# Reordered Chebyshev steps: projection ahead of the prefix sums, transpose and output projection last, two result buffers

### What does this kernel compute?

```python
    # layer 1 (before): windowed attention, gate, x = x + s * g
    xn = _layernorm(x, axis=-1)
    # s: Chebyshev attention, B = 4, S = 1024, 16 heads of 8
    qkv = jnp.einsum('bsd,ed->bse', xn, W_in)
    xq = jnp.clip(q * inv_sqrt_d, -1.0 + EPS_CLAMP, 1.0 - EPS_CLAMP)
    xk = jnp.clip(k * inv_sqrt_d, -1.0 + EPS_CLAMP, 1.0 - EPS_CLAMP)
    Tq, Tk = _cheb(xq), _cheb(xk)
    kv_beta = jnp.cumsum(Tk * v[:, :, :, None, :], axis=2) * beta
    k_beta = jnp.cumsum(Tk.sum(axis=-1), axis=2) * beta
    num = (Tq * kv_beta).sum(axis=3)
    den = (Tq.sum(axis=-1) * k_beta).sum(axis=3)
    s = jnp.einsum('bsd,ed->bse', num / (den[..., None] + EPS_DEN), W_out)
    # g: top-2 mixture of experts, layernorm, silu
    for e in range(n_exp):
        cw = jnp.sum(jnp.where(topk_idx == e, topk_w, 0.0), axis=-1)
        y = jax.nn.gelu(flat @ w1[e].T + b1[e], approximate=False) @ w2[e].T + b2[e]
        out = out + y * cw[:, None]
    g = _silu(_layernorm(out + hidden_states, ln_w, ln_b))
    x = x + s * g
```

### What was edited?

PE, in step c: the projection of tile c + 2 moves from behind the prefix sums to the place ahead of the second up-projection, where the output projection of c - 1 stood; the transpose of result c - 1 moves from the head of the step to behind the fourth up-projection, and the output projection of c - 1 to the very end. ACT's copies move with them: the copy of the transposed result goes behind the fourth gelu pair, the value copy ahead of the second, the scaled copy of the output projection to the head of the next step. DVE alternates between two result buffers, `yn` and `sg`, and waits for the transpose of two tiles back. The semaphore counts are shifted to match.

```diff
--- before.py
+++ after.py
@@ -218,7 +218,7 @@
         shift = sb("shift", [P, 3])
         kv = sb("kv", [P, 2, ORD * SW])
         pr = sb("pr", [P, ORD, SW])
-        nd, oc, oct_ = yts[:, 0:SW], yn, ynt
+        nd, oc, oct_ = yts[:, 0:SW], [yn, sg], ynt
         dn = sb("dn", [P, 2, H])
         stats2 = sb("stats2", [P, B, 6])
         mv2 = sb("mv2", [P, 2, B, 2])
@@ -716,24 +716,25 @@
             polynomials(1)
             for c in range(NT):
                 i = c - LEAD
+                if c > 1:
+                    s1_copy(c - 2)
                 last_copy(c - 1)
-                if c:
-                    oc_copy(c - 1)
                 if i == -1:
                     rows_copy(0)
                 gelus(i + 1, 0)
                 y_copy(i - 1)
-                if c:
-                    s1_copy(c - 1)
-                gelus(i + 1, 1)
                 if c + 2 < NT:
                     v_copy(c + 2)
+                gelus(i + 1, 1)
                 gelus(i + 1, 2)
                 if c + 2 < NT:
                     polynomials(c + 2)
                 gelus(i + 1, 3)
+                if c:
+                    oc_copy(c - 1)
                 if i >= -1:
                     rows_copy(i + 2)
+            s1_copy(NT - 2)
             oc_copy(NT - 1)
             s1_copy(NT - 1)
 
@@ -940,7 +941,7 @@
 
                 after(pe, s_v_copied, c)
                 after(pe, s_clipped, c)
-                after(pe, s_s1_copied, c - 2)
+                after(pe, s_s1_copied, c - 3)
                 nc.tensor.matmul(p_ps[:, 0:3 * C], xn1t_all[:, c, :], w_in[:, :], start=True, stop=True).then_inc(s_projected2, 1)
 
             def sums(c):
@@ -954,10 +955,10 @@
             def transpose_out(c):
 
                 pe.wait_ge(s_outs, CHEB2 * (c + 1))
-                pe.wait_ge(s_v_copied, min(c + 3, NT))
-                pe.wait_ge(s_clipped, min(c + 3, NT))
+                pe.wait_ge(s_v_copied, min(c + 4, NT))
+                pe.wait_ge(s_clipped, min(c + 4, NT))
                 after(pe, s_s1_copied, c)
-                nc.tensor.transpose(o_ps, oc[:, :], eye_sb[:, :]).then_inc(s_oc_transposed, 1)
+                nc.tensor.transpose(o_ps, oc[c % 2][:, :], eye_sb[:, :]).then_inc(s_oc_transposed, 1)
 
             def project_out(c):
 
@@ -1014,23 +1015,23 @@
                 if i == -1:
                     pe.wait_ge(s_slots, 1)
                     transpose_rows(0)
-                if c:
-                    transpose_out(c - 1)
                 up(i + 1, 0)
                 down(i, 0)
-                if c:
-                    project_out(c - 1)
+                if c + 2 < NT:
+                    project(c + 2)
                 up(i + 1, 1)
                 down(i, 1)
                 sums(c)
-                if c + 2 < NT:
-                    project(c + 2)
                 up(i + 1, 2)
                 down(i, 2)
                 up(i + 1, 3)
+                if c:
+                    transpose_out(c - 1)
                 if i >= -1:
                     transpose_rows(i + 2)
                 down(i, 3)
+                if c:
+                    project_out(c - 1)
             transpose_out(NT - 1)
             project_out(NT - 1)
 
@@ -1307,8 +1308,8 @@
                 done(nc.vector.tensor_tensor(nd[:, :], nd[:, :], pr[:, 4, :], ALU.add))
                 done(nc.vector.tensor_scalar(dn[:, 0, :], nd[:, C:SW], 1e-7, None, ALU.add))
                 done(nc.vector.reciprocal(dn[:, 1, :], dn[:, 0, :]))
-                after(dve, s_oc_transposed, c)
-                done(nc.vector.tensor_tensor(oc[:, :].rearrange("p (h d) -> p h d", d=D), nd[:, 0:C].rearrange("p (h d) -> p h d", d=D),
+                after(dve, s_oc_transposed, c - 1)
+                done(nc.vector.tensor_tensor(oc[c % 2][:, :].rearrange("p (h d) -> p h d", d=D), nd[:, 0:C].rearrange("p (h d) -> p h d", d=D),
                                              dn[:, 1, :].unsqueeze(2).to_broadcast([P, H, D]), ALU.mult))
                 assert at[0] == CHEB2 * (c + 1)
 
```

### Where does the old version spend its time?

How to read it: one execution, slowest core, us unless ns; L and a number is a source line. 1 busy time by engine, 2 the same in 40 slices (tenths; PEclk the granted TensorE clock), 3 DMA queues, 4 the chain that set the end, 5 groups by cost and what they waited for, 6 DMA issues and landing times.

```text
span 881.3 us, 21985 instructions
## 1 busy us (share of the span) xinstructions
PE 583.4 (66%) x7047; PEld 394.8 (45%) x7047; DVE 652.7 (74%) x1667; ACT 444.7 (50%) x1075; POOL 434.3 (49%) x697
## 2 busy tenths in 40 slices
PE   1888788878788878853544277777777777732120
PEld 0465555555555555542222145555555555421110
DVE  4588777777777777755878078989898989737766
ACT  1365555545555555521343277878787878400001
POOL 3134444544444555442777444444444444277873
PEclk9999999999999999985575599999999999955555
DMA  9920000000000000000111303333333332112221
GB/s 236 344 59 3 3 3 0 0 0 0 0 0 0 0 0 0 2 1 12 52 49 66 99 25 97 97 97 97 97 97 97 97 97 97 36 48 66 57 66 51
DMA packets 64527, 49.53 MB, mean 56 GB/s; under 512 B 10057, under 2 KB 55377, under 8 KB 64465
## 3 DMA queue, kind: packets, MB, share of 16 engines
q1 hardware_dynamic: 59328, 39.74, 14.4%
q0 software_dynamic: 5136, 9.02, 3.8%
HBM read 18.83 MB, written 18.35 MB: 42 GB/s over the span
## 4 chain that ended last, share of the span: by engine, by line
PE 32%; DVE 24%; POOL 17%; issue 17%; ACT 5%; DMA 2%; DVEq 2%; SPq 0%; POOLq 0%; ACTq 0%
POOL experts_sb L541 7%; POOL xbuf L528 7%; PE m_ps L988 4%; PE p_ps L869 4%; PE e_ps L1000 4%; DVE yts L1306 3%; PE q_ps L899 2%; PE y_ps L951 2%; ACT vd L603 2%; PE p_ps L944 2%; DVE x_all L1151 2%; DVE pr L1303 2%; DVE rot L1120 2%; ACT xs L608 1%; PE y_ps L832 1%
## 5 line engine op out<-in xcount | busy, mean ns | idle before, releaser
L576 ACT ACTIVATE pexp<-e_ps 128x512 f32<-128x512 f32 x128 | 76.4, 597 | 76.3 <-PE e_ps L816 74.7
L988 PE MATMUL m_ps<-xs,wb 128*128 128x512 f16 x276 | 80.6, 404 | 19.7 <-issue 18.4
L1087 DVE TENSOR_REDUCE mneg<-m_ps 128x4 bf16<-128x512 f32 x128 | 84.5, 681 | 5.1 <-PE m_ps L783 5.0
L541 POOL DMA_INDIRECT experts_sb<-ybuf,slots x64 | 66.1, 1033 | 28.7 <-issue 18.5
L528 POOL DMA_INDIRECT xbuf<-x,slots x64 | 63.3, 990 | 33.9 <-issue 19.2
L492 POOL COPY xs<-xs 128x128 f16<-128x128 f16 x32 | 12.8, 400 | 107.3 <-ACT xs L608 107.3
L603 ACT COPY vd<-p_ps 64x64 f32<-64x64 f32 x128 | 27.0, 211 | 73.1 <-DVE early L1122 70.8
L1046 PE MATMUL e_ps<-b_sb,cwt 8*128 8x128 f32 x64 | 16.6, 436 | 63.7 <-ACT cwt L744 63.7
L832 PE MATMUL y_ps<-pexp,vd 128*32 128x128 f32 x512 | 55.1, 284 | 2.7 <-ACT pexp L576 0.6
L1262 DVE TENSOR_SCALAR early<-p_ps 128x256 f32<-128x256 f32 x32 | 13.6, 424 | 55.3 <-ACT vs L650 55.3
L960 PE MATMUL p_ps<-eye_sb,yn 128*128 128x128 f32 x32 | 11.6, 364 | 63.7 <-DVE yn L1311 63.7
(11 more groups left out here) (218 smaller groups left out, 2125.6 us busy)
## 6 DMA issues: line engine op xcount, KB each, us to landing
wb<-experts_sb SPq DMA_DIRECT2D x46, 256.0 KB, 2.4
xbuf<-zero_sb SPq DMA_DIRECT2D x23, 256.0 KB, 4.3
xs<-xbuf SPq DMA_DIRECT2D x23, 256.0 KB, 3.0
ybuf<-rt SPq DMA_DIRECT2D x23, 256.0 KB, 2.5
experts_sb<-in_experts_w SPq DMA_DIRECT2D x8, 512.0 KB, 6.5
x_all<-in_x SPq DMA_DIRECT2D x8, 256.0 KB, 5.5
xbuf<-x,slots POOLq DMA_INDIRECT x64, 2.2
experts_sb<-ybuf,slots POOLq DMA_INDIRECT x64, 2.6
```

The costliest lines, as they stand in the source:

```text
L541: nc.gpsimd.indirect_dma_start(yg[:, 2 * (B * n + b) + k, :], None, ybuf, bass.IndirectOffsetOnAxis(ap=slots[:, k, B * n + b:B * n + b + 1 ...
L576: nc.scalar.activation(pexp[:, j, :, :], e_ps[j % 2][:, :, :], ACT.Exp, scale=float(D) ** -0.5).then_inc(exp_ready.sem, 1)
L988: last = nc.tensor.matmul(u_ps[f % 2], wb1[:, i % 2, f, a, :], xg16[:, i % 2, b, :], start=k == 0, stop=k == len(PARTS) - 1)
L1087: nc.vector.tensor_reduce(mneg[:, n.batch, j // 2, (j % 2) * NG:(j % 2) * NG + NG], m_ps[j % 2][:, :, :], AX.X, ALU.max, negate=True).then ...
```

### What were the times without the change?

| | |
|---|---|
| time, median of 3 runs | 885.68 us (882.62 to 885.87) |
| the profiled execution: time, span | 883.1 us, 881.3 us |
| busy over the span | PE 66%, DVE 74%, ACT 50%, POOL 49% |
| 520 to 760 us: busy | PE 189.2, DVE 214.1, ACT 198.0, POOL 103.2 of 240 us |
| 520 to 760 us: granted TensorE clock | 0.96 |
| one step with an expert pass (first up at 604.36 and at 615.08) | 10.72 us |
| subtraction on POOL (L535), four a step | 1.16 to 1.27 us each |
| the end: last rows copied, store, first gather | 768.49, 769.11 + 2.28, 771.65 us |
| share of L541 (gathers) in the chain from 735 us to the end | 44.3% |

### Faster or slower?

New time over old: 0.9894, so faster.

The changed kernel takes 875.19 us (median of 4 runs, 873.23 to 875.52) against 884.86 us of the kernel before beside it (4 runs): ratio 0.9894, 95% interval 0.9875 to 0.9912. It is faster, by more than was forecast. The profiled execution took 875.52 us and its span is 873.7 us; before it was 883.1 and 881.3 us.

A forecast was written before the change was run, and what follows sets the result against it. The prediction took one PE and ACT loop of 10.72 us to bound the expert steps and the gathers the end. From 885.7 us it took 2.8 and 2.3, giving 880.6; it predicted 880.5 us, between 875.0 and 886.0.

The forecast's parts named there:

- What binds: In the 23 expert-pass steps: one closed loop through ACT and PE sets the 10.72 us turn; DVE is 0.40 us looser.
- The term of the steps: 23 expert-pass steps: PE's stretch loses 0.28 us, ACT's copy adds 0.16 us; net 0.12 us a step, 2.8 us.
- projection and prefix sums only swap: In PE's stretch between first and third up-projection: the two only change places; only the output projection's 0.28 us is removed.
- The term of the end: At the end, the last expert-rows copy leaves its place behind the transposed result's copy, from 768.33 to 766.2: 2.3 us.
- The first seven steps: Steps ahead of the expert passes: they gain nothing that lasts, since the expert pass waits for the scatter.
- The feared loss: DVE also meets GpSimd's fourth subtraction, growing some 0.9 us to 11.2 us a step: 11 us lost, about 894 us.

The follow-up runs named there:

- second comparison: The whole change, unchanged, timed again with more rounds beside the kernel before on one chip: 875.51 us against 883.23, ratio 0.9921 (0.9897 to 0.9946).

### Why was the prediction right in direction and too small?

The kernel got faster mainly because the transposed result and its output projection were taken from where others wait for them: from PE's stretch between the first and the third up-projection, and from ahead of the last copy of expert rows, which the gathers wait for. Shown by halves: with that move alone, the projection left in its old place, the kernel took 873.85 us beside 875.51 us with the whole change and 883.23 us before, a ratio of 0.9905 against 0.9921 (0.9941 in another comparison, without the whole change beside it; the whole change had 0.9894 in its first). With the projection moved alone it ran at 1.0041, slower.

The forecast was 5.1 us; the medians gave 9.7 us and in a second comparison 7.7 us, and the traces assign 6.3 to 7.0 us. It was too small because its sum, 2.8 us in the steps and 2.3 us at the end, had three things at nothing: the time that PE's clock spends at its lower level (some 2 us went with it), the scatter with the first rows copy (0.6 to 1.2 us), and what follows the last copy (0.3 to 0.5 us). Its step term was too large as well.

- *What binds.* The forecast took one closed turn for the limit of a step: ACT copies the gathered rows (the rows copy), PE runs from the first to the third up-projection, ACT works from there to the next rows copy. DVE was to be 0.40 us behind. That was right. With the projection moved alone DVE idled 1.47 us a step and the step grew from 10.72 to 10.82 us; DVE set nothing.
- *The term of the steps, forecast at 0.12 us a step, 2.8 us in 23.* This term was mis-sized, by a factor of two and more, and in the direction of too much. The output projection's exit from PE's stretch alone gave 0.11 us (10.72 to 10.61), close to the forecast. But the forecast said that "projection and prefix sums only swap", and that failed: ahead of the second up-projection, between matmuls on 16-bit data, the projection takes 0.70 us where it took 0.65 to 0.66 behind the prefix sums. The step after is 10.67 us, a gain of 0.05, about 1.1 us in 23 steps.
- *The term of the end, forecast at 2.3 us,* because ACT's copy of the last expert rows (the last copy), which the gathers wait for, no longer stands behind the copy of the transposed result. Right. With the last copy put first in the kernel before, and nothing else, the kernel ran at 0.9969, 3.3 us by medians and about 2.3 us in the trace. From the last rows copy to the last copy, traces without a stretch at the lower clock there took 18.8 us with the old order of the result and 16.6 us after. In the kernel after, the last copy put back came 1.75 us later.
- *The first seven steps, forecast to gain nothing that lasts.* Not quite. They became shorter, and though the expert passes still wait for the scatter, its 64 issues spread over 81.3 and 80.5 us in two traces of the kernel after instead of 81.6 (82.2 in another trace of the same code as before); that the shorter steps did it is not shown. The first rows copy also no longer stands behind the copy of a transposed result: it starts 1.05 us behind the start of the transposes, not 1.43. Together the first rows copy comes 0.6 to 1.2 us sooner after the first scatter.
- *What the forecast had at nothing: the clock.* Its sum took 23 equal steps of 10.72 us and gave no time to PE's lower clock. This step of the forecast failed, and it made the sum too small by more than any other. From the first rows copy to the last copy the kernel after is 262.5 and 262.7 us, before 267.9: 5.2 to 5.4 us less. The steps (0.9 us in the 20 from the third rows copy on) and the end (2.2 us) explain 3.1; some 2 us are left. They go, most of them, with one stretch at the lower clock: each such stretch makes a step 1.65 to 1.67 us longer (12.37 against 10.72, 12.34 against 10.67), and in this part of the kernel the granted clock was at its lower level for 30.5 us before, for 27.8 and 27.3 us after. In one trace of the kernel after the time is missing between the last rows copy and the last copy, where the result in its old place took 20.9 us with a stretch at the lower clock in it (the kernel before) and 18.8 us without (the projection alone moved), and the kernel after 16.6 us without; in the other it is missing in the first two expert steps (22.4 us, 7.3 of them at the lower level, against 24.4 with 10.0). The 20 steps between hold five such stretches each, before and after. All three kernels with the result in its old place spend 30.5 to 32.3 us at the lower level, all five traces with it moved 24.9 to 27.8 us. That the result's move is what spares the stretch is only argued from that; why the clock falls less often stays open.
- *The feared loss.* The strongest way to lose was that DVE, in a new phase, would be stretched by all four of POOL's subtractions in a step. It is stretched by two instead of three, now that it runs ahead, and from 520 to 760 us its busy time fell from 214.1 to 194.4 of 240 us.

Added up, the traces give 0.6 to 1.2 us from the first scatter to the first rows copy, 5.2 to 5.4 us from there to the last copy and 0.3 to 0.5 us behind it: 6.3 to 7.0 us, against 7.7 us in the second comparison and 9.7 us in the first. What is left, 0.7 to 1.4 us of the second and 2.7 to 3.4 us of the first comparison, no trace assigns. The spread of the runs is a likely part of it: the kernel before had medians of 884.86, 882.69 and 883.23 us in three comparisons, and single runs from 880.46 to 886.55 us.

### What carries over to other kernels?

Find the one turn through the engines that closes on itself with no slack, and take out of it whatever no one in it waits for; work moved into a wait costs nothing, here an output projection put where PE stood idle. An engine that is busy 89% of the stage (DVE, 214.1 of 240 us) may still be off that turn: giving it slack alone, by moving the projection ahead, brought nothing, and the step grew by 0.10 us with PE's dearer projection. Look at the last step by itself as well: an order that is harmless in a running pipeline can hold up the stage that follows it. And count the stretches at the lower clock before and after: here some 2 us went with one fewer, more than the ordinary steps gave.

### What did the runs show of the hardware?

- Of a DVE instruction and a subtraction of POOL that meet, some are stretched until the other has ended, however small they are. In the kernel before, the addition of 144 columns (`yts<-pr`) took 1.19 us in most expert steps and 0.31 us where POOL was quiet. After the change an instruction on 16 columns (`dn<-yts`) started at 607.27 and ended at 608.29, just behind POOL's 607.01 + 1.24 = 608.25 us; it took 1.02 us, where the same one took 0.17 before. The reduction of 640 columns and the products with PSUM were not stretched (0.80 and 0.60 us beside a subtraction). In the rows below the one that started second was stretched: with POOL ahead the addition of one row took 1.77 us, with the addition ahead by 0.10 us it kept its 0.90 us and the subtraction took 1.82 us instead of 1.16. Of before, and of the result's move alone, second trace:

```profile
606.62 1.16 POOL L535 TENSOR_TENSOR vd<-rot,vd 128x512 f16<-128x512 f32 x1 [1.76 <-ACT vd L695]
606.77 1.77 DVE L1286 TENSOR_TENSOR kv<-kv,early 1x720 f32<-1x720 f32 x1
...
611.37 1.16 POOL L535 TENSOR_TENSOR vd<-qt,vd 128x512 f16<-128x512 f32 x1 [1.78 <-ACT vd L695]
611.50 1.19 DVE L1306 TENSOR_TENSOR yts<-pr 128x144 f32<-128x144 f32 x1
```

```profile
635.25 0.90 DVE L1287 TENSOR_TENSOR kv<-kv,early 1x720 f32<-1x720 f32 x1
635.35 1.82 POOL L535 TENSOR_TENSOR pexp<-rot,pexp 128x512 f16<-128x512 f32 x1 [2.00 <-ACT pexp L695]
```

The Trainium skill, "GPSIMD Engine Reference", section "1. Specifications", says that POOL shares its SBUF interfaces with VectorE and contends with DVE instructions that have two SBUF inputs or run in a mode that uses two ports. Both stretched additions have two SBUF inputs, the reduction and the products have one, and the trace agrees; the stretched instruction on 16 columns has one, and whether it ran in such a mode no run here shows.
- The place of a matmul among others changes its cost: the same f32 projection takes 0.65 us behind f32 prefix sums and 0.70 us between matmuls on f16. What of the place does it, no run here separates.
- PE's clock fell for about 3.4 us at a time in the middle of steady work; the 11 us ahead of one fall ran at 2.4 GHz with PE busy 78% of the time. Each such stretch made a step 1.65 to 1.67 us longer. In the steady steps the falls came every third or fourth step before, every fourth after, and every fourth or fifth with the result's move alone.
